# An adaLN block with eight experts: the seven-product form for all six late experts, token sums moved into and behind stage one

## The edit

The ordinary expert goes (`gate_up`, `down`, `first_step`, `first_share` and their weight splits). WIN, the number of experts with seven products, is 6 instead of 5. The token sums of stretch 0 are made in iterations B and B+1 of stage one, the eight steps of stretch 1 and the first weight sums in iteration B+2, the low halves of stretch 1 and all of stretches 2 and 3 within the units of the first late expert. In the last iteration the four first products of unit 0 stand where two gate and up products of the ordinary expert stood. The units 0 and 1 of the first late expert have no down products between theirs. ScalarE's first weight splits move behind hidden_high(q, 1).

```diff
-WIN = LATE - 1
+WIN = LATE
...
+        work = [[hf[1], last_work[1], u3, c21], [vxf[:, i * TB:(i + 1) * TB] for i in range(4)], last_work, last_work]
...
# GpSimd, stage one
+            def tokens_step(m, i):
...
+                    out_, k, tokens = ((a, 0, left), (b, 0, right), (c, 1, right))[i]
+                    pool.tensor_tensor(out_, h2h[:, k, tokens], h2l[:, k, tokens], ALU.add).then_inc(s["remade_ready"], 1)
+                if i == 3:
+                    pool.wait_ge(s["remade_ready"], count + 3)
+                    pool.tensor_tensor(d, c, b, ALU.subtract).then_inc(s["remade_ready"], 1)
...
+                if first_time(q, B):
+                    for i in range(4):
+                        tokens_step(0, i)
+                if first_time(q, B + 2):
+                    combine_weights(0, 0)
                 hidden_low(q, 2)
                 attention_low(b2, 0)
+                if first_time(q, B + 2):
+                    combine_weights(0, 1)
                 hidden_low(q, 3)
 
+                if first_time(q, B):
+                    tokens_step(0, 4)
+                    tokens_step(0, 5)
+                if first_time(q, B + 1):
+                    combo_low(1, 0)
+                    combo_low(2, 0)
+                if first_time(q, B + 2):
+                    tokens_step(1, 0)
+                    tokens_step(1, 1)
                 divided(b2, 1)
+                if first_time(q, B):
+                    tokens_step(0, 6)
                 attention_low(b2, 1)
                 hidden_low(q, 4)
+                if first_time(q, B + 2):
+                    tokens_step(1, 2)
+                    tokens_step(1, 3)
                 hidden_low(q, 5)
                 route_order(b3)
+                if first_time(q, B + 2):
+                    for i in range(4, 8):
+                        tokens_step(1, i)
...
+                if first_time(q, B):
+                    tokens_step(0, 7)
+                if first_time(q, B + 1):
+                    combo_low(3, 0)
+                    combo_low(4, 0)
# GpSimd, first late expert
+            def tokens_within(u):
+
+                if u in (1, 2):
+                    combo_low(2 * u - 1, 1)
+                    combo_low(2 * u, 1)
+                if u in (2, 7):
+                    tokens_step(2 + u // 7, 0)
...
+                if u in (6, 11):
+                    for i in range(1, 5):
+                        combo_low(i, 2 + u // 11)
...
-                    elif m == 2 and j == 0:
-                        combine_weights(e + 1)
+                    elif m == NW - 1 and j < 2:
+                        combine_weights(e + 1, j)
# ScalarE, last iteration
                 if first_time(q, B + 3):
-                    first_late(2)
-                    first_late(3)
-                    act.wait_ge(s["ye_done"], TT * (EARLY * (B - 1) + 1))
-                    split_dn(0, EARLY)
...
                 hidden_high(q, 1)
+                if first_time(q, B + 3):
+                    first_refill(2)
+                    first_refill(3)
# TensorE
                 if first_time(q, B + 3):
-
-                    gate_up(0, 0)
-                    gate_up(0, 1)
+                    pe.wait_ge(s["max_done"], GROUPS * B)
+                    pe.wait_ge(s["exp_done"], GROUPS * B)
+                    first_products(0, 0, 0)
                 second_down(0)
...
-                if opening(e, m, j, 2):
-                    down(NB - 1, 2 * j + half)
-                else:
+                if not opening(e, m, j, 2):
                     down_part(*unit_behind(e, m, j, 2), range(BT * half, BT * (half + 1)))
...
-            run_first_late(first_step)
             run_combined(step)
```

More of the change, by code:

```diff
@@ L211, in adaln_block @@
         wqhf, wqlf, wohf, hhf, hlf, qhf, qlf = (v[:, :, :].rearrange("p a b -> p (a b)") for v in (wq_h, wq_l, wo_h, hh, hl, qh, ql))
+        klf, ahf, alf = (v[:, :, :].rearrange("p a b -> p (a b)") for v in (kl, ah, al))
         def piece512(v, i):
@@ L225, in combo @@
             return (piece512(wqlf, m) if m < 3 else wohf), (hhf, hlf, qhf, qlf)[m]
-        x1l = [v.rearrange("p (t d) -> p t d", t=TT) for v in combos]
+        x1l = [v.rearrange("p (t d) -> p t d", t=TT) for v in last_work]
         gbr = tq[:, :, :, :].rearrange("p g q c -> p (g q c)").rearrange("p (b d) -> p b d", b=4)
@@ L569, in route_order @@
                                        ALU.mult).then_inc(s["weighed_ready"], 1)
+            def tokens_step(m, i):
+                left, right = slice(TW * m, TW * m + TB), slice(TW * m + TB, TW * (m + 1))
+                a, b, c, d = work[m]
+                count = 8 * m
+                if i < 3:
+                    if i == 0:
+                        if m == 0:
+                            pool.wait_ge(s["qh_ready"], B)
+                            pool.wait_ge(s["ql_ready"], B)
+                            pool.wait_ge(s["kl_ready"], B)
+                            pool.wait_ge(s["xn1_ready"], TT * B)
+                        if m == 1:
+                            pool.wait_ge(s["pv_done"], GROUPS * B)
+                        if m == 2:
+                            pool.wait_ge(s["t2_done"], B)
+                            pool.wait_ge(s["h2l_ready"], B)
+                            pool.wait_ge(s["hidel_ready"], CHUNKS * B)
+                            pool.wait_ge(s["combo_lo"], 4)
+                        if m == 3:
+                            pool.wait_ge(s["combo_lo"], 12)
+                    out_, k, tokens = ((a, 0, left), (b, 0, right), (c, 1, right))[i]
[3 more added lines that the diff above has]
+                    pool.tensor_tensor(d, c, b, ALU.subtract).then_inc(s["remade_ready"], 1)
+                if i == 4:
+                    pool.wait_ge(s["remade_ready"], count + 4)
+                    pool.tensor_tensor(b, b, a, ALU.subtract).then_inc(s["remade_ready"], 1)
+                if i == 5:
+                    pool.wait_ge(s["remade_ready"], count + 5)
+                    pool.tensor_tensor(c, c, b, ALU.subtract).then_inc(s["remade_ready"], 1)
+                if i == 6:
+                    pool.wait_ge(s["remade_ready"], count + 5)
+                    pool.tensor_tensor(a, h2h[:, 1, left], h2l[:, 1, left], ALU.add).then_inc(s["remade_ready"], 1)
+                if i == 7:
+                    pool.wait_ge(s["remade_ready"], count + 7)
+                    pool.tensor_tensor(a, a, c, ALU.subtract).then_inc(s["remade_ready"], 1)
@@ new lines, in combo_low @@
+            def combo_low(i, m):
+                pool.wait_ge(s["combo_hi"], 4 * m + i)
+                hi, lo = combo(i, m)
+                if i == 1:
+                    pool.wait_ge(s["gue_done"], CHUNKS * TW // S * (m + 1))
+                if i == 2:
+                    if m == 0:
+                        pool.wait_ge(s["vp_done"], B)
+                    elif m == 1:
+                        pool.wait_ge(s["op_done"], B)
+                    else:
+                        pool.wait_ge(s["ye_done"], TT * EARLY * B)
+                if i == 3 and m == 0:
+                    pool.wait_ge(s["sc_done"], GROUPS * B)
+                    pool.wait_ge(s["scr_written"], 64 * B)
+                if i == 4 and m == 0:
+                    pool.wait_ge(s["qe_ready"], 2 * B)
+                pool.tensor_tensor(lo, work[m][i % 4], hi, ALU.subtract).then_inc(s["combo_lo"], 1)
@@ new lines, in combine_weights @@
+            def combine_weights(e, half):
+                a11, a12, a21, a22 = (staged_gu[:, i, :] for i in range(4))
+                if half == 0:
+                    wait(pool, s["gu_in"], 32 * (EARLY + 1 + e))
+                    if is_first(e):
+                        pool.wait_ge(s["pv_done"], GROUPS * B)
+                        pool.wait_ge(s["exp_done"], GROUPS * B)
+                    pool.tensor_tensor(sums[:, 0, :], a21, a22, ALU.add).then_inc(s["sums_ready"], 1)
+                    wait(pool, s["sums_ready"], 4 * e + 1)
+                    pool.tensor_tensor(sums[:, 1, :], sums[:, 0, :], a11, ALU.subtract).then_inc(s["sums_ready"], 1)
+                else:
+                    pool.tensor_tensor(a21, a11, a21, ALU.subtract).then_inc(s["sums_ready"], 1)
+                    wait(pool, s["sums_ready"], 4 * e + 2)
+                    pool.tensor_tensor(sums[:, 2, :], a12, sums[:, 1, :], ALU.subtract).then_inc(s["sums_ready"], 1)
@@ L620, in _ @@
             run_stage_one(iteration)
[L624 to L679, removed]
             def finish(i):
@@ L709, in step @@
                         low_halves(*unit_behind(e, m, j, 1))
-                    if is_first(e) and m == 0:
-                        combo_low(j + 1, NW - 1)
+                    if is_first(e):
+                        tokens_within(IJ * m + j)
                     if is_last(e):
@@ L812, in attention_high, with refill_gu, refill_dn, first_refill @@
                     act.activation(ah[:, half, :], aT[:, half, :], ACT.Copy).then_inc(s["ah_ready"], 1)
```

(176 more changed lines are left out.)

123 lines of the change are left out of this document (39 added, 84 removed).

## What the kernel has to compute

```python
h = layernorm(x) * (1 + ca) + sa
x = x + ga * attention(h)                 # 16 heads of 16
h = layernorm(x) * (1 + cb) + sb          # router: softmax, top-p 0.9 -> w
for e in range(8):                        # gate_w, up_w (512 x 256), down_w (256 x 512)
    y = (silu(h @ gate_w[e].T) * (h @ up_w[e].T)) @ down_w[e].T
    out = out + y * w[:, e:e + 1]
x = x + gb * out
```

## Baseline

| | |
|---|---|
| median of 3 runs | 1289.01 us (1288.76 to 1290.78) |
| profiled execution, its own time | 1290.95 us |
| span of the profiled execution | 1289.2 us |
| mean granted TensorE clock | 0.982 |
| TensorE matmul busy | 1223.9 us (95%) |
| VectorE busy | 996.1 us (77%) |
| ScalarE busy | 678.1 us (53%) |
| GpSimd busy | 627.7 us (49%) |
| chain that ended last | PE 77%, issue 8%, POOL 7%, DVE 6%, ACT 2% |

### Its profile

One profiled execution on the slowest core, in us unless ns is written; L12 is line 12 of the kernel. 1 busy time (PEld: TensorE's weight loads), 2 busy tenths in 40 slices (PEclk: granted clock), 3 DMA queues, 4 the chain that ended last, 5 costly groups with the idle time before them and its releaser, 6 DMA issues.

```text
span 1289.2 us, 26811 instructions
## 1 busy us (share of the span) xinstructions
PE 1223.9 (95%) x9884; PEld 809.7 (63%) x9884; DVE 996.1 (77%) x1798; ACT 678.1 (53%) x1248; POOL 627.7 (49%) x706
## 2 busy tenths in 40 slices
PE   5679999999999999789999999999999999998997
PEld 4347777777777776565556666566656656665655
DVE  4768888888888876445557787977987897789888
ACT  3467777777777765533444434543534354453342
POOL 3245565555665654534454453234335333536785
PEclk9779999999999999989999999999999999999999
DMA  6432322223222431010001000000010003000122
GB/s 203 135 79 71 79 72 77 77 74 78 75 71 71 98 77 34 10 50 1 1 1 49 1 1 1 27 24 1 1 50 1 1 2 114 2 1 25 58 91 91
DMA packets 81987, 63.67 MB, mean 49 GB/s; under 512 B 7329, under 2 KB 76865, under 8 KB 81729
## 3 DMA queue, kind: packets, MB, share of 16 engines
q1 hardware_dynamic: 81856, 61.95, 16.7%
HBM read 44.99 MB, written 16.81 MB: 48 GB/s over the span
## 4 chain that ended last, share of the span: by engine, by line
PE 77%; issue 8%; POOL 7%; DVE 6%; ACT 2%; DMA 0%; DVEq 0%; POOLq 0%; SPq 0%; ACTq 0%
PE bank L1554 34%; PE bank L1874 21%; PE bank L1931 12%; PE bank L1663 4%; POOL kst L704 3%; PE bank L1642 3%; PE bank L1622 2%; DVE mx L1228 1%; POOL acc L694 1%; PE bank L1673 1%; ACT prob L791 1%; POOL acc L696 0%; DVE th_e L1202 0%; DVE hf_e L1207 0%; POOL hid_el L555 0%
## 5 line engine op out<-in xcount | busy, mean ns | idle before, releaser
L1554 PE MATMUL bank<-h2h,gu_h 128*128 128x256 f16 (+1 forms) x640 | 190.4, 298 | 3.3 <-DVE hT L1384 3.0
L1554 PE MATMUL bank<-h2l,gu_h 128*128 128x256 f16 (+1 forms) x640 | 189.6, 296 | 0.0
L1554 PE MATMUL bank<-h2h,gu_l 128*128 128x256 f16 (+1 forms) x640 | 189.5, 296 | 0.0
L704 POOL TENSOR_TENSOR kst<-q,qst 128x512 f16<-128x512 f32 x80 | 93.1, 1164 | 197.9 <-ACT qst L1009 197.9
L1931 PE MATMUL bank<-dn_h,qst 128*128 128x256 f16 x640 | 174.5, 273 | 1.5 <-DVE acc L1358 1.2
L1931 PE MATMUL bank<-dn_h,kst 128*128 128x256 f16 x640 | 174.4, 273 | 0.0
L1931 PE MATMUL bank<-dn_l,qst 128*128 128x256 f16 x640 | 174.4, 273 | 0.0
L1228 DVE TENSOR_REDUCE mx<-bank 128x8 f32<-128x2048 f32 x64 | 146.3, 2286 | 11.5 <-PE bank L1622 11.4
L1046 ACT ACTIVATE prob<-bank 128x512 f32<-128x512 f32 x80 | 47.8, 597 | 198.0 <-PE bank L1874 198.0
L791 ACT ACTIVATE prob<-bank 128x2048 f32<-128x2048 f32 x64 | 120.1, 1877 | 57.7 <-PE bank L1642 57.7
L704 POOL TENSOR_TENSOR kst<-hT,qst 128x512 f16<-128x512 f32 x80 | 94.2, 1177 | 114.0 <-ACT qst L1009 113.9
(11 more groups left out here) (235 smaller groups left out, 3263.3 us busy)
## 6 DMA issues: line engine op xcount, KB each, us to landing
qst<-q_scratch SPq DMA_DIRECT2D x96, 64.0 KB, 3.0
kst<-k_scratch SPq DMA_DIRECT2D x96, 64.0 KB, 3.0
xa<-in_x SPq DMA_DIRECT2D x16, 256.0 KB, 2.9
staged<-in_gate_t SPq DMA_DIRECT2D x8, 512.0 KB, 3.7
staged<-in_up_t SPq DMA_DIRECT2D x8, 512.0 KB, 4.6
staged<-in_down_t SPq DMA_DIRECT2D x8, 512.0 KB, 5.8
xr<-in_x SPq DMA_DIRECT2D x16, 256.0 KB, 2.8
residual<-xr SPq DMA_DIRECT2D x16, 256.0 KB, 2.2
```

The lines of the kernel that those rows point to most:

```text
L704: pool.tensor_tensor(hidw_l[:, j, tokens], hf[half], hidw_h[:, j, tokens], ALU.subtract).then_inc(s["hidw_lo"], 1)
L1554: mm = pe.matmul(dst, w, a, start=(i == 0), stop=(i == len(terms) - 1))
```

## A guess before measuring

TensorE was taken to bound the kernel where the change acts, busy nearly without a gap from 579 us on. Terms: -10.4 + 2.6 + 4 + 1 + 5 = +2.2 us, about 1291.3 us, range 1283.5 to 1298.

## Timing with the edit

New time over old: 1.0062, so slower.

| | before | changed |
|---|---|---|
| median | 1289.89 us (4 runs, 1288.76 to 1291.06) | 1297.58 us (4 runs, 1295.97 to 1298.71) |
| ratio to before | | 1.0062, 95% interval 1.0050 to 1.0073 |
| span of the profiled execution | 1289.2 us | 1295.7 us |
| TensorE matmul busy | 1223.9 us | 1214.7 us |
| VectorE busy | 996.1 us | 1034.2 us |

The change makes the kernel 0.62% slower, 7.7 us by the medians. TensorE is busy for 9.2 us less, and the profiled span is 6.5 us longer.

What follows compares the result with a forecast made beforehand.

Steps and rivals of the forecast that it cites:

- 48 wide matmuls fewer give back 10.4 us: Ordinary expert's 384 wide matmuls against 336 for seven block products in 16 units: 10.4 us gained, down products the same.
- 12 instead of 24 wide matmuls run ahead, 2.6 us: Last iteration of stage one: only one unit's four first products run ahead, 2.6 us lost.
- The opening without down products, 4 us: First two units: TensorE has 4.5 us of matmuls against VectorE's 6.0 us, plus down weights and Silu table load; 4 us lost.
- Token sums within the first late expert, 1 us: Token sums of the last two stretches go onto GpSimd within that expert; 1 us lost for late low halves.
- The end of stage one, restart near 583 us, 5 us in the sum: About 14 us of GpSimd sums and steps delay the last hid_el; TensorE restarts near 583 instead of 579 us, costing 4 to 5.
- A lower clock after a longer gap would cost more on top: A lower granted clock after a longer TensorE gap (0.77 in 545 to 560 us) would add cost; no size given.
- the 2 us expected from moving ScalarE's weight splits: End of stage one: ScalarE's weight splits move out of the way, 2 us back.

## Looking back

### Why the prediction came out as it did

The kernel was forecast slower by 2.2 us, at 1291.3 us, with a range up to 1298; it is slower by 7.7 us, at 1297.58 us, close to the end of the range. The direction held, and so did the kind of cause: other engines' preparing in the way of TensorE. Its place did not: the forecast had 5 us at the end of stage one and 1 us within the first late expert, and against the kernel before the trace has 0.7 and 9.2 us. That the time is in the range is in part luck, as two terms were too high while one was far too low.

The main cause of the outcome: the token and weight sums of the seven-product form were made beside the ordinary expert, in which TensorE was busy for 116.00 of 116 us and GpSimd for only 60.49. With that expert gone they fall on the end of stage one and on the first late expert, and TensorE waits there. With all of this work narrowed to 8 of 512 columns the changed kernel took 1279.75 us, 17.3 us less, and was 9.8 us faster than before. Narrowed part by part, the work of iteration B+2, the last but one of stage one, costs 7.1 us, that within the first late expert 8.8, that of iterations B and B+1 0.9 us, together 16.8.

Point by point (a unit is 1024 tokens by 128 hidden columns, a stretch four units):

- *48 wide matmuls fewer give back 10.4 us.* Held as far as the runs show. The profile counts 9836 matmuls instead of 9884, TensorE's busy time fell by 9.2 us (1223.9 to 1214.7), and without the displaced work the kernel gained 9.8 us.
- *12 instead of 24 wide matmuls run ahead, 2.6 us.* Not measured by itself.
- *The opening without down products, 4 us.* Too high for what was named. With the first expert's token work narrowed, TensorE waited 1.3 us in the opening. In the changed kernel the first two units last 2.7 us longer than that (14.7 against 12.0 us), but through the token work: 1.9 us are VectorE's two down splits, which take 2.67 us beside GpSimd's low halves and products instead of 0.75. Together that is the 4 us of the forecast, for another reason. Why the opening itself costs less was not worked out.
- *Token sums within the first late expert, 1 us.* This is the step that failed. Narrowed, they gave 8.8 us; the expert shrank from 120.7 to 111.5 us. The forecast counted late low halves alone. It left out that GpSimd's work slows VectorE's splits in the opening (most of the 2.7 us), and that ScalarE waits too: it waited 1.41 us for the last token step of stretch 2 before four copies in a row, and only behind them stood the copy that the next unit's products need. Timeline of ScalarE in the changed kernel:

```profile
623.76 0.63 ACT L907 ACTIVATE h2h<-k 128x512 f16<-128x512 f32 x1 [1.41 <-POOL xn L604]
...
625.86 0.57 ACT L1072 ACTIVATE xr<-bank 128x512 f32<-128x512 f32 x1
```

  That unit began 10.0 us after the one before it instead of 7.15. Around the sums of stretch 3 the units lasted 9.6, 8.4 and 7.7 us, with 2.5 us of TensorE's wait for one low half of GpSimd. Narrowing ScalarE's copies alone gave back 2.1 us around them in the trace and 1.7 us of the kernel's time. So most of the cost is not theirs; that it is GpSimd coming late is what the waits suggest.
- *The end of stage one, restart near 583 us, 5 us in the sum.* The restart was read rightly: the last early down product starts at 582.29 us. The cost was too high. The down products came 5.6 us later than before, without the difference at the start of the trace. But behind those products TensorE of the kernel before stood still for 3.2 us (575.7 to 578.9 us), which the forecast took off, and then ran at the lower clock, which cost it 1.7 us (next point) and which the forecast left out. The changed kernel goes on at once and at the full clock. By the trace 0.7 us are left. That understates the price of the displaced work: with the work of iteration B+2 narrowed the time falls by 7.1 us, and the down products start at 570.84 us, 2.3 us earlier than in the kernel before. That fits the 2 us expected from moving ScalarE's weight splits, a move that was not run by itself. It isn't the place of the work alone. With the eight token steps moved behind the last low halves the down products started 8.4 us earlier in the trace and the kernel gained only 0.9 us (1295.30 us), within the error: the steps then ran beside VectorE's weight splits, and both slowed.
- *A lower clock after a longer gap would cost more on top.* There are such stretches, but not more of them than before. In the changed kernel, after a wait of 3.6 us, down products of 256 columns go at 0.11 us apart up to 568.84 us and at 0.21 us from there, the lower level of 1.2 GHz. With the work of iteration B+2 narrowed the clock in 560 to 579 us was 1.00. Timeline of TensorE in the changed kernel:

```profile
568.59 0.27 PE L1586 MATMUL bank<-dn_l,hid_eh 128*128 128x256 f16 x1
...
569.26 0.42 PE L1586 MATMUL bank<-dn_h,hid_el 128*128 128x256 f16 x1
```

  The kernel before has the same behind its own pause. Its wide matmuls go 0.22 us apart up to 579.75 us and 0.43 us apart from there to 583.16 us, eight times, which is 1.7 us lost:

```profile
578.88 0.38 PE L1554 MATMUL bank<-h2h,gu_h 128*128 128x512 f16 x1 [2.98 <-DVE hT L1384]
...
579.75 0.63 PE L1554 MATMUL bank<-h2l,gu_h 128*128 128x512 f16 x1
580.17 0.63 PE L1554 MATMUL bank<-h2h,gu_l 128*128 128x512 f16 x1
```

  The windows view from 579 to 590 and from 545 to 600 us, first of the kernel before, then of the changed one, has the granted clock as the first number behind the five engines:

```profile
579.00:590.00 11.00, 11.00 (x44) 4.63 (x43) 7.52 (x10) 4.68 (x9) 10.61 (x8) 0.84 0.00 1
545.00:600.00 55.00, 49.31 (x320) 31.77 (x319) 27.10 (x53) 21.76 (x45) 25.93 (x26) 0.91 0.09 30
```

```profile
579.00:590.00 11.00, 8.81 (x50) 4.48 (x51) 8.89 (x16) 8.61 (x17) 1.80 (x2) 1.00 0.00 0
545.00:600.00 55.00, 41.23 (x278) 26.75 (x279) 34.04 (x63) 25.51 (x56) 32.46 (x36) 0.94 0.05 16
```

  From 545 to 600 us the clock is 0.91 before and 0.94 in the changed kernel, so by these rows the clock is not what makes the changed kernel slower. What it adds to the 7.1 us of the work of iteration B+2 was not separated.

Summed with the measured terms: -10.4 + 2.6 (the forecast's, not measured) + 1.3 for the opening + 9.2 for the token work, then 0.7 for the end of stage one, 1.3 for the unit at 1041 us and 1.0 of difference at the start of the trace give 5.7 us, beside 6.5 us by the spans and 7.7 by the medians. The terms from the trace are rough to about 1 us.

### What to carry to other kernels

A phase that is slow on the bottleneck engine may be the place where other engines do their preparing for nothing; before it is replaced by a leaner one, add up that preparing (here 17.3 us were at stake against 10.4 us of products) and ask which phase can take it. Busy time per unit doesn't show the room. In 595 to 711 us the token work made GpSimd busy for 27.6 us more (79.66 against 52.10 with it narrowed) in a phase of 116 us that had room for it by the sum, and it still cost 8.8 us. Where engines run in order, what counts is the one small copy or split behind the burst that the bottleneck waits for. Narrowing the suspected work part by part and then all of it prices such a cause well, as the sum of the parts is checked against the whole. And a pause of the bottleneck that the old kernel had at the seam counts with what it cost behind it: here 3.2 us of standing still and 1.7 us at the lower clock.

### What the runs showed of the hardware

VectorE and GpSimd slow each other when both read two operands from SBUF. VectorE's weight split of 384 columns (sum of weight blocks and its high half, both in SBUF) takes 0.55 us alone and 1.50 us beside GpSimd's token steps, that of 512 columns 0.68 and 1.64 us; GpSimd's step goes from 1.15 to between 1.5 and 1.6 us at such times. VectorE's block sums, with one input in PSUM, keep their 0.69 us while GpSimd works. The Trainium skill, SBUF — State Buffer, section "Who interferes with whom", says that a VectorE instruction with two SBUF inputs contends with a GpSimd instruction that reads SBUF, and that one with at most one SBUF input, outside the 2-port modes, doesn't; the trace agrees with both. The same section calls the contention an exclusive lock. A single pair agrees with that: at 1048 us in the changed kernel a GpSimd product kept its 1.16 us, and the down split of 256 columns beside it took 1.38 instead of 0.41 us and ended 0.3 us behind it. Where steps and splits follow one another without a pause, both sides became longer; whether they then take the lock by turns is not in the trace.
